# A quarter of the gathers of target rows moved from the attention loop into the feature stage

### Which function is being tuned?

```python
x, src, dst, ...                                  # x (100000, 16) f32, src and dst (50000,) int32
h = jnp.maximum(_layernorm(x, axis=-1), 0.0)
x = x + _L0_gnn_ref(h, edge_attr_16, W_msg, b_msg, W_attn, b_attn, src, dst)
h = jnp.maximum(_layernorm(x, axis=-1), 0.0)
x = x + _L1_gnn_ref(h, src, dst, edge_weight)     # reads h[src] and h[dst]
...
# _L0: e1 = (efeat @ W_msg + b) * h[src];  e2 = (efeat @ W_attn + b) * h[src]
#      softmax of e2 over the edges with one dst, ft = segment_sum(e1 * attn, dst)
```

### What does the change do?

98 of the 392 tiles of target rows are gathered in the feature stage, whose GpSimd queue was empty, into an SBUF tile that lives to the end of the attention stage (`x` is an input, so nothing has to be ready first but the indices). The indices of all tiles are loaded once at the start of that stage. The GpSimd queue of that stage waits for all of them. The attention loop gathers three tiles in place of four per chunk; SyncE stores the 98 early tiles with one DMA (98 x 64 bytes per partition) at the start of the attention stage.

```diff
+EARLY = 98
-def features(core, io, d):
+def features(core, io, d, m, xd):
     ...
+        @block.gpsimd
+        def _(pool):
+            pool.wait_ge(at_in, DMA)
+            for t in range(EARLY):
+                gather_target(nc, pool, io, m, xd, t, xd_got)
+            pool.wait_ge(xd_got, EARLY * DMA)
+
         @block.sync
         def _(sp):
+            sp.dma_start(m["at_b"][:], io["dst_ext"][1:1 + EP].rearrange("(p t) -> p t", p=P)).then_inc(at_in, DMA)
     ...
+def gather_target(nc, pool, io, m, xd, t, got):
+
+    nc.gpsimd.indirect_dma_start(
+        out=xd[:, t, :], out_offset=None, in_=io["x"][:, :],
+        in_offset=bass.IndirectOffsetOnAxis(ap=m["at_b"][:, t:t + 1], axis=0)).then_inc(got, DMA)
+
-def attention(core, io, d, m):
+def attention(core, io, d, m, xd_all):
     ...
+    R = (ET - EARLY) // NCH
-    xd_idx, xd_rows = sb("att_xdi", [P, 2, C], I32), sb("att_xdr", [P, 2, C, D])
+    xd_idx = sb("att_xdi", [P, 2, R], I32)
+    xd_rows = sb("att_xdr", [P, 2, R, D])
     ...
             def loads(c, i, k):
-                since(sp, xd_got[k], i * (C * DMA))
-                sp.dma_start(xd_idx[:, k, :], at_b[:, cols(c * C, C)]).then_inc(xdi_in[k], DMA)
+                since(sp, xd_got[k], i * (R * DMA))
+                sp.dma_start(xd_idx[:, k, :], at_b[:, cols(EARLY + c * R, R)]).then_inc(xdi_in[k], DMA)
     ...
             def keep_targets(c, i, k):
-                sp.wait_ge(xd_got[k], (i + 1) * (C * DMA))
-                sp.dma_start(xd[:, cols(c * C, C), :], xd_rows[:, k]).then_inc(xd_kept[k], DMA)
+                sp.wait_ge(xd_got[k], (i + 1) * (R * DMA))
+                sp.dma_start(xd[:, cols(EARLY + c * R, R), :], xd_rows[:, k]).then_inc(xd_kept[k], DMA)
     ...
             source_idx(1, 0, 1)
+            sp.dma_start(xd[:, 0:EARLY, :], xd_all[:]).then_inc(early_kept, DMA)
     ...
             keep_targets(NCH - 1, LOOP - 1, 1)
+            sp.wait_ge(early_kept, DMA)
     ...
-                for t in range(C):
+                for t in range(R):
                     nc.gpsimd.indirect_dma_start(
                         out=xd_rows[:, k, t, :], out_offset=None, in_=io["x"][:, :],
     ...
-        features(core, io, d)
-        core.end_stage()
-        attention(core, io, d, m)
-        core.end_stage()
+        with ExitStack() as early:
+            m["at_b"] = sb("targets_b", [P, ET], I32, ctx=early)
+            xd = sb("target_rows", [P, EARLY, D], ctx=early)
+            features(core, io, d, m, xd)
+            core.end_stage()
+            attention(core, io, d, m, xd)
+            core.end_stage()
```

More of the change, by code:

```diff
@@ L329, in features @@
     LOOP = NT // GN // 2
+    at_in, xd_got = sem("ft_at_in"), sem("ft_xd_got")
     with ctx, nc.Block() as block:
+        @block.gpsimd
[4 more added lines that the diff above has]
+            pool.wait_ge(xd_got, EARLY * DMA)
         @block.sync
         def _(sp):
+            sp.dma_start(m["at_b"][:], io["dst_ext"][1:1 + EP].rearrange("(p t) -> p t", p=P)).then_inc(at_in, DMA)
             for i, _ in passes(sp, LOOP):
@@ L414, in attention @@
     one = lambda *names: (sem(f"att_{n}") for n in names)
-    consts, state_in, zeros_in, filled, own = one("consts", "state_in", "zeros_in", "filled", "own")
+    consts, state_in, zeros_in, filled, own, early_kept = one("consts", "state_in", "zeros_in", "filled", "own", "early_kept")
     hs_in, hb_out, hb_in, w_out, x_done, pen_read = one("hs_in", "hb_out", "hb_in", "w_out", "x_done", "pen_read")
```

### What does the profiler show before the change?

The page is one execution under the profiler, slowest core; times in us unless marked ns, Lnnn a source line. Parts: engine busy times, 40 slices in busy tenths (PEclk is TensorE's granted clock), DMA queues, the critical chain, the costliest instruction groups (busy, mean ns, idle before and its releaser), DMA issues. The chain is left out here.

```text
span 7217.8 us, 60077 instructions
## 1 busy us (share of the span) xinstructions
PE 3391.3 (47%) x11892; PEld 1929.7 (27%) x11892; DVE 4246.3 (59%) x9678; ACT 1237.5 (17%) x2818; POOL 4273.4 (59%) x3924
## 2 busy tenths in 40 slices
PE   1777676767211111128840002215531115999999
PEld 0444444444111111115530001102210113444444
DVE  7998898888755555546651123335665654444443
ACT  1434333433100000000000000000000002333333
POOL 1777777777688888877747757747745772000000
PEclk9999999999999999999999999999999999777777
DMA  5222222222222222210011111122216662111110
GB/s 208 52 52 54 52 52 52 54 52 51 58 32 31 31 31 38 31 7 11 11 24 7 6 23 7 7 42 13 13 8 161 128 122 82 46 51 46 51 46 27
DMA packets 610279, 337.16 MB, mean 47 GB/s; under 512 B 489000, under 2 KB 573954, under 8 KB 608951
## 3 DMA queue, kind: packets, MB, share of 16 engines
q1 hardware_dynamic: 386832, 257.54, 12.8%
q0 software_dynamic: 169344, 55.81, 9.6%
q10 hardware_dynamic: 54054, 23.29, 1.2%
HBM read 190.08 MB, written 152.49 MB: 47 GB/s over the span
## 5 line engine op out<-in xcount | busy, mean ns | idle before, releaser
L550 PE MATMUL p_w<-att_ef,att_w 17*128 17x512 f32 x784 | 704.1, 1075 | 401.4 <-DMA att_ef<-in_ef_t 329.4
L764 POOL DMA_INDIRECT l_nodes<-ms_total,ms_to x392 | 617.0, 1574 | 134.5 <-issue 120.8
L795 PE MATMUL p_ms<-one_only,ms_same_before 128*128 128x49 bf16 x392 | 85.7, 219 | 1071.1 <-DVE ms_same_before L884 1071.1
L506 POOL DMA_INDIRECT att_xdr<-in_x,att_xdi x392 | 500.4, 1277 | 119.5 <-issue 119.5
L497 POOL DMA_INDIRECT att_xsr<-x_and_h,att_xsi x392 | 409.7, 1045 | 267.4 <-DMA att_xsi<-in_src_s 148.6
L1305 POOL DMA_INDIRECT final_nodes<-fs_rows,fs_idx x392 | 404.0, 1031 | 253.5 <-DMA fs_rows<-t3c_rows 133.6
L515 POOL DMA_INDIRECT att_nodes<-att_rows,att_end x392 | 456.0, 1163 | 127.1 <-issue 125.4
L1124 POOL DMA_INDIRECT gf_rows<-t_rows,gf_idx x392 | 373.4, 952 | 193.3 <-issue 125.0
L1124 POOL DMA_INDIRECT g_rows<-t3b_rows,g_idx x392 | 372.3, 950 | 186.1 <-issue 125.3
L749 POOL DMA_INDIRECT ms_a<-att_nodes,ms_idx x392 | 396.4, 1011 | 138.5 <-issue 104.6
L1124 POOL DMA_INDIRECT g_rows<-t3a_rows,g_idx x392 | 372.3, 950 | 170.7 <-issue 124.2
(11 more groups left out here) (282 smaller groups left out, 8436.1 us busy)
## 6 DMA issues: line engine op xcount, KB each, us to landing
final_nodes<-att_zeros SPq DMA_DIRECT2D x98, 512.0 KB, 2.7
ng_f<-final_nodes SPq DMA_DIRECT2D x56, 896.0 KB, 4.5
ms_srow<-in_src_rows SPq DMA_DIRECT2D x28, 896.0 KB
x_and_h<-ft_row ACTq DMA_DIRECT2D x14, 896.0 KB, 3.6
att_pen<-pen_row SPq DMA_DIRECT2D x98, 128.0 KB, 3.3
t3c_rows<-y SPq DMA_DIRECT2D x1, 12544.0 KB
fs_rows<-t3c_rows SPq DMA_DIRECT2D x28, 448.0 KB
nb_a<-att_nodes SPq DMA_DIRECT2D x28, 252.0 KB
```

The source lines that it names most:

```text
L506: nc.gpsimd.indirect_dma_start(out=xd_rows[:, k, t, :], out_offset=None, in_=io["x"][:, :], in_offset=bass.IndirectOffsetOnAxis(ap=xd_idx[ ...
L550: mm = nc.tensor.matmul(p_w[u][:, q, :], weights[:, (2 * q + u) * P:(2 * q + u + 1) * P], ef[:, k, :], start=True, stop=True)
L764: nc.gpsimd.indirect_dma_start(out=d["a1"][:, :], out_offset=bass.IndirectOffsetOnAxis(ap=to_idx[:, g, t:t + 1], axis=0), in_=total[:, g, ...
```

### How fast was the old version?

| | |
|---|---|
| time, median of 3 runs | 7210.77 us (7209.69 to 7217.3) |
| span of the profiled execution | 7217.8 us |
| busy over the span: DVE, POOL, PE, ACT | 59%, 59%, 47%, 17% |
| feature stage, first x load issued to first load of the attention stage issued | 32.80 to 133.90 us |
| POOL in the feature stage | no instruction |
| attention stage, to the last scatter issued | 133.90 to 1880.64 us |
| first and last gather of target rows start | 146.7 and 1858.6 us |
| feature stage, 75 to 85 us: DVE busy, share of the DMA engines | 9.34 of 10 us, 0.71 |

### What did the forecast say?

The prediction took GpSimd's indirect DMAs to bound the attention loop, with VectorE close behind. It summed -137 us in the loop, +48 in the feature stage and +3 for the store to -86: 7125 us, range 7085 to 7165.

### Faster or slower?

The kernel needs nearly the same time, 0.34% more.

The changed kernel takes 7235.78 us (median of 10, 7225.21 to 7248.95) beside 7211.9 us for the kernel before in the same session: ratio 1.0034, 95% interval 1.0024 to 1.0043. It is slower by 24 us, between 17 and 31. The profiled execution has a span of 7230.1 us, against 7217.8.

A forecast was written before the change was run, and what follows sets the result against it.

The forecast's parts named there:

- What bounds the loop: Attention loop: GpSimd's twelve indirect DMAs per chunk and the idle time before them fill the window; a chunk takes 17.5 us.
- One gather less saves 1.26 to 1.60 us: Attention loop: taking one target gather out of each chunk saves 1.4 us, 137 us over 98 chunks, between 123 and 157.
- VectorE close behind: Attention loop: it can shorten by about 1.5 us per chunk, a little more with smaller waits, before VectorE sets it.
- Feature stage +48 us: Feature stage: at 1.7 us per early gather under VectorE's work, 56 are done at 129 us, 42 remain; 48 us added.
- 3 us for the extra store: Start of the attention stage: storing the early tiles adds 3 us.
- The way to a slower kernel: Blocked early gathers add 73 us; the loop, VectorE and ScalarE binding, gives back only 49: 7235 us; slower had chance 0.03.

The follow-up runs named there:

- the feature part alone: The kernel before, with the 98 early gathers issued in the feature stage, all four tiles still gathered per chunk and the early tile not stored: ratio 1.0117.

### Why was the prediction wrong?

The change moves 98 of 392 gathers of target rows out of the attention loop, where GpSimd is always occupied, into the feature stage, where it was idle. The prediction was 7125 us (7085 to 7165); measured were 7235.8 us, slower than before by 24 us instead of faster by 86.

The main cause: the attention loop gave back 0.3 us per chunk, not the 1.4 us predicted, while the longer feature stage cost the predicted 48 us (47.2 in the trace). The attention stage became 31.7 us shorter; with the loop's part of the change alone, the early rows left out, the kernel took 30 us less (7227.39 beside 7257.45 us).

- *What bounds the loop: GpSimd's twelve indirect DMAs per chunk, back to back.* Right as an observation: its busy time and the 0.3 us before each instruction fill the window before and after. But a part of that busy time is waiting for VectorE, so it is no measure of what GpSimd needs.
- *One gather less saves 1.26 to 1.60 us, taken as 1.4, since the excess over 0.95 us is waiting behind VectorE operations, "which stay".* This step failed. The waiting was recognised and then treated as a fixed amount. It is not: eleven DMAs per chunk are busy for 13.9 us, as twelve were, because the scatters, moved forward by the missing gather, now start under VectorE's scans and products and take 1.49 instead of 1.15 us (1.49, 1.50, 1.98 and 0.97 us in one chunk, where 1.01, 1.41, 0.97 and 0.97 us stood). The two engines wait for each other in a ring: the last scan of a chunk ends 9.9 us after GpSimd's last gather of source rows, with either kernel (the rows must land and pass ScalarE), and GpSimd cannot get past the scans. So an ordinary chunk went only from 17.34 to 17.28 us. The rest of the 0.3 us came from ten of 84 chunks that took 19.2 to 19.6 us before and had no counterpart after; why they occurred is open. When the four scans per chunk were replaced by one-operand reductions of nearly the same duration, the loop with three gathers ran at 15.8 us per chunk and with four at 17.1 us, so there the missing gather was worth 1.3 us. When the order of scatters and target gathers was swapped, the waits stayed in their places and changed hands (scatters 1.36, target gathers 1.44 us).
- *VectorE close behind, at about 16 us.* Right: with the scans replaced the loop fell to 15.8 us and VectorE's wait for the exponentials vanished. In the changed kernel VectorE still waited 1.2 us per chunk, so its limit was not what stopped the gain.
- *Feature stage +48 us.* Right in sum, by luck, with two errors that cancel. The early gathers took 1.44 us each under VectorE's work, not 1.7, so 66 and not 56 were out by its end (93 us at 1.7 us would make 55), and the last ended at 170.9 us, not at 182. But the prediction let the attention stage begin with the last gather, and it began 10.3 us later; 8.06 us of that are the drain of GpSimd's queue. With the feature part alone the attention stage began 44.9 us later and took 1747.8 us against 1752.1.
- *3 us for the extra store.* Not seen: VectorE's first copy of the loop started 17.4 us after the stage began before the change, and 17.3 us after it.
- *The way to a slower kernel* was seen, and its 7235 us is the measured time, but by luck: +73 in the feature stage and -49 in the loop, where the runs show +47 and -32 (and 8 us are open). ScalarE and VectorE did not become binding, GpSimd stayed without a gap. It was given 3 chances in 100, too few for a term whose size hung on waits that nobody had moved yet.

The stages explain 15.6 of the 24 us. The rest is open. The last stage, untouched, ran at a mean granted TensorE clock of 0.75 of full speed (2.4 GHz is 1.00) before and 0.76 after between 6100 and 7150 us, and of 0.72 and 0.78 in the profiled executions of the kernels with the loop's part alone and with the feature part alone. A few us between medians may arise there; no run isolates it.

The Trainium skill says in "GPSIMD Engine Reference", section 8 (Key points), that GpSimd shares its SBUF interfaces with VectorE and that there is contention with VectorE instructions that have two SBUF inputs or run in a 2-port mode. The runs here agree for two SBUF inputs: a scatter that starts under a scan takes up to 1.98 us, and one that starts under a reduction with one input 0.97 to 1.01 us. Whether a 2-port mode does the same, no run here shows.

### What carries over to other kernels?

A wait inside an instruction that is always busy is no constant to subtract: ask which operation of the other engine it sits behind, and where each instruction lands once the sequence is shorter. When GpSimd issues indirect DMAs next to long two-operand VectorE operations, and VectorE in turn waits for what GpSimd gathered, both engines' rhythms can lock, and removing one issue can return almost nothing; test the gain of a removal in the loop alone before paying for it elsewhere. Look at single chunks too: here a mean gain of 0.3 us was 0.06 us in the ordinary chunk and the rest from a few long ones. An idle engine is not free room either: where the stage's own work ends about 40 us before the moved work does, as here, those 40 us are paid, and closing GpSimd's queue behind 98 gathers added 8 us to it.

### What did the runs show of the hardware?

- An indirect DMA issue that needs 0.94 to 0.97 us undisturbed, and that starts under a VectorE scan or a product of two SBUF operands, does not end before about 0.8 us after that operation does: when it starts early in a scan, it takes 1.4 to 2.0 us. Reductions with one operand (0.97 to 1.01 us), a product with one operand in PSUM (0.97 us) and clearing a tile (0.94 to 0.95 us) do not stretch it.
- The drain of GpSimd's queue at a stage's end took 8.06 us after 98 gathers issued back to back, though the last had landed before it began, and 0.03 us where the stage had no DMA of GpSimd; at the end of the attention stage it took 2.77 us with three gathers of target rows per chunk and 3.01 us with four, in the kernel before:

```profile
L442 POOLq DRAIN  x1: 3010/3010/3010, 1882.0 to 1882.0; - x1
```

  What sets its length was not tried.
